# Four-layer graph network on 6,250 nodes: node tables loaded slice by slice, feature sums by way of DRAM

**Profile.** One profiled execution on the slowest core, in us unless ns is written; L12 is line 12 of the kernel. 1 busy time (PEld: TensorE's weight loads), 2 busy tenths in 40 slices (PEclk: granted clock), 3 DMA queues, 4 the chain that ended last, 5 costly groups with the idle time before them and its releaser, 6 DMA issues.

```text
span 3191.6 us, 60095 instructions
## 1 busy us (share of the span) xinstructions
PE 2421.8 (76%) x17774; PEld 1951.0 (61%) x17775; DVE 1531.1 (48%) x3488; ACT 849.1 (27%) x1301; POOL 1404.1 (44%) x1502
## 2 busy tenths in 40 slices
PE   3799999899999943999969994899702077777766
PEld 2677777688688832888858883233201076666654
DVE  5677667533211164333343333788793033333368
ACT  0088888645100042000010000344302000000045
POOL 3522222123000021122214445777777777777775
PEclk9899999999899975999989996899955555555578
DMA  5589999922888716888869996455436354444411
GB/s 155 147 255 292 296 292 292 306 72 68 253 282 283 250 42 198 269 268 266 269 196 284 290 292 183 126 140 136 140 92 181 106 137 105 106 108 107 108 32 29
DMA packets 437653, 594.58 MB, mean 186 GB/s; under 512 B 156263, under 2 KB 286516, under 8 KB 437046
## 3 DMA queue, kind: packets, MB, share of 16 engines
q1 hardware_dynamic: 254379, 386.03, 39.9%
q10 hardware_dynamic: 132995, 132.97, 13.4%
q0 software_dynamic: 50208, 74.70, 9.8%
HBM read 460.05 MB, written 133.83 MB: 186 GB/s over the span
## 4 chain that ended last, share of the span: by engine, by line
PE 41%; POOL 25%; issue 12%; DMA 12%; ACT 4%; DVE 4%; SPq 1%; ACTq 1%; DVEq 0%; POOLq 0%
POOL rows L956 24%; PE ps L1685 22%; DMA slices<-adjacency 3%; PE ps L1565 3%; PE ps L1556 2%; ACT wide L1183 2%; PE ps L1626 2%; ACT slices L1183 2%; DMA x_rows<-yb 2%; PE ps L1751 1%; PE ps L1840 1%; PE ps L1752 1%; DMA adjacency<-wide 1%; DMA rows<-x_rows,src_i 1%; PE ps L1722 1%
## 5 line engine op out<-in xcount | busy, mean ns | idle before, releaser
L956 POOL DMA_INDIRECT rows<-x_rows,src_i x832 | 833.7, 1002 | 255.9 <-issue 248.7
L1685 PE MATMUL ps<-slices,wide 128*128 128x250 f16 x7350 | 827.9, 271 | 43.1 <-DMA slices<-adjacency 43.0
L1685 PEld LDWEIGHTS ps<-slices,wide 128*128 128x128 f16 x7350 | 715.5, 98 | 131.3 <-issue 23.1
L1626 PE MATMUL ps<-sums_b,rows 128*128 128x57 f32 x800 | 195.1, 422 | 232.6 <-DMA rows<-x_rows,src_i 170.5
L1626 PEld LDWEIGHTS ps<-sums_b,rows 128*128 128x128 f32 x800 | 178.2, 328 | 249.2 <-issue 141.5
L991 POOL TENSOR_TENSOR ea_one<-ea,ones 128x64 f32<-128x64 f32 x250 | 125.7, 505 | 413.4 <-DMA ea<-in_edge_attr 374.0
L1565 PE MATMUL ps<-rows,sums_b 128*32 128x128 f32 x2000 | 279.6, 286 | 13.0 <-DMA ea<-in_edge_attr 7.6
L1626 PE MATMUL ps<-sums_b,slices 128*128 128x57 f32 x864 | 205.7, 418 | 72.4 <-DVE sums_b L2347 70.8
L2359 DVE TENSOR_TENSOR wide<-wide,ps 128x57 f32 x416 | 89.2, 214 | 337.3 <-PE ps L1626 308.5
L1565 PEld LDWEIGHTS ps<-rows,sums_b 128*32 128x32 f32 x2000 | 206.5, 114 | 62.5 <-issue 51.2
L1626 PEld LDWEIGHTS ps<-sums_b,slices 128*128 128x128 f32 x864 | 196.2, 332 | 74.0 <-DVE sums_b L2347 70.3
(11 more groups left out here) (388 smaller groups left out, 3545.9 us busy)
## 6 DMA issues: line engine op xcount, KB each, us to landing
slices<-adjacency SPq DMA_DIRECT2D x525, 437.5 KB, 5.4
rows<-in_edge_attr SPq DMA_DIRECT2D x250, 256.0 KB
adjacency<-wide ACTq DMA_DIRECT2D x91, 437.5 KB, 4.1
adjacency<-slices ACTq DMA_DIRECT2D x84, 437.5 KB, 3.7
x_of_edges<-rows SPq DMA_DIRECT2D x108, 256.0 KB, 2.2
slices<-x_of_edges ACTq DMA_DIRECT2D x108, 256.0 KB
rows<-x_rows,src_i POOLq DMA_INDIRECT x832
hT<-src_high ACTq DMA_DIRECT2D x52, 204.0 KB
```

The lines of the kernel that those rows point to most:

```text
L956: pool.indirect_dma_start(out=packed[i][:, c, :], out_offset=None, in_=table, in_offset=bass.IndirectOffsetOnAxis(ap=rows_of, axis=0)).the ...
L1626: mm = pe.matmul(ps_a[i][:, width * h:width * (h + 1)], of[:, n, :], weighted[:, i, n, :, :].rearrange("p h w -> p (h w)"), start=(c == 0) ...
L1685: mm = pe.matmul(ps_d[b], high_low[:, part, QS * s + q, :], slices[:, s, PN * q:PN * (q + 1)], start=(s == 0 and q == 0 and part == 0), st ...
```

**Timings so far.**

- median of 3 runs (lowest to highest): 3206.15 us (3200.6 to 3206.31)
- profiled execution, its span: 3193.23 us, 3191.6 us
- PE, PEld busy: 2421.8 us (76%), 1951.0 us (61%)
- DVE, ACT, POOL busy: 1531.1, 849.1, 1404.1 us
- mean granted clock of PE: 0.826 of full speed
- HBM read, written: 460.05 MB, 133.83 MB

**Task.**

```python
x = layernorm(x + L0(x))   # sum of 128 edge features per target node, then a two-layer MLP
x = layernorm(x + L1(x))   # sum of neighbours x[src], W1, batch norm, relu, W2, batch norm, relu(h + x)
x = layernorm(x + L2(x))   # mean of neighbours, twice: relu(mean @ W1l + x @ W1r), then mean(h) @ W2l + h @ W2r
x = layernorm(x + L3(x))   # attention: softmax over each node's edges, incl. the mean edge attribute of the node
# L3 needs, per node: deg = segment_sum(1, col), loop_attr = segment_sum(edge_attr_16, col) / max(deg, 1)
# and per edge a_edge = edge_attr_16 @ W_edge . att_edge; L2 needs 1 / max(deg, 1)
```

**Modification.**

- The load of a node table is cut into its slices. Each is issued between the row loads of the stage that writes it, once the pairs that hold its rows are stored: in d0 three pairs behind, in d1c two pairs behind, and for d2a after the loads of the second dense product.
- `nsum` is stored to DRAM in d0 and loaded again at the start of d1c. The 13 products run between the transposes of d1c, and ScalarE copies their results instead of VectorE.
- 1/count is made before the last pair of d1c; its broadcast is issued after the first block's loads of the second dense product. The lists of edges are made beside the first block of that product.
- The low parts of the tables are made before the check for uncovered rows.

```diff
@@ -342,6 +343,7 @@
         ps_x = ps[0][:, 0:HEADS * W]
         ps_xn = ps[0][0:1 + EF, 256:256 + W]
         ps_m = ps[7]
+        ps_n = ps[5]
...
         FREED = HALF * RING
         PIECES = -(-N // 512)
         W3_AT = ((0, 1), (2,))
-        SUM_BANKS = 6
...
-            def load_table(k, a):
+            def load_slice(k, a, s):
 
                 if k > 0:
-                    sp.wait_ge(slice_used, SL * NS * k)
-                for s in range(SL):
-                    full = min((s + 1) * QS * P, N // P * P)
-                    to = table[:, s, 0:full - s * QS * P].rearrange("p (q f) -> p q f", f=P)
-                    sp.dma_start(to, a[s * QS * P:full, :].rearrange("(q r) f -> r q f", r=P)).then_inc(slice_in[s], 16)
-                sp.wait_ge(table_zero, k + 1)
-                sp.dma_start(table[0:N % P, SL - 1, (QS - 1) * P:QS * P], a[N // P * P:N, :]).then_inc(slice_in[SL - 1], 16)
+                    sp.wait_ge(slice_used, SL * (NS * k - 1) + s + 1)
+                full = min((s + 1) * QS * P, N // P * P)
+                to = table[:, s, 0:full - s * QS * P].rearrange("p (q f) -> p q f", f=P)
+                if s == SL - 1:
+                    sp.wait_ge(table_zero, k + 1)
+                sp.dma_start(to, a[s * QS * P:full, :].rearrange("(q r) f -> r q f", r=P)).then_inc(slice_in[s], 16)
+                if s == SL - 1:
+                    sp.dma_start(table[0:N % P, s, (QS - 1) * P:QS * P], a[N // P * P:N, :]).then_inc(slice_in[s], 16)
+
+            def pairs_of(s):
+                return min(NP, -(-(s + 1) * QS * P // PN))
+
+            def stored_first(s_, n):
+                for s in range(2):
+                    sp.wait_ge(*s_.stored(s, (n + 1 - s) // 2))
...
-            def load_dense(k, rows_of, s_, free):
+            def last_counts():
+                sp.wait_ge(sums_out, 48)
+                sp.dma_start(rcnt, rcnt_d.unsqueeze(0).to_broadcast([P, N])).then_inc(sums_in, 16)
+
+            def load_dense(k, rows_of, s_, free, ahead=None):
 
                 def body(q, u, b, first):
                     for s in range(SL):
...
+                    if ahead and isinstance(q, int) and q == 0:
+                        ahead()
...
-            load_rows_twice(d0, t["x"])
-            sp.wait_ge(d0.done, NP)
-            stored(d0)
-            for n in range(2):
-                sp.wait_ge(adj_stored[n], 16 * SL * ((NP + 1 - n) // 2))
-            sp.wait_ge(prep_dve, 9)
-            sp.wait_ge(push_zeroed, 16 * 2 * HEADS)
-            load_table(0, x1_d)
-            sp.wait_ge(node_sums, 1 + PIECES)
-            sp.dma_start(sums_d, nsum[0:1 + HEADS, 0:N]).then_inc(sums_out, 16)
+            def load_x(q):
+                sp.dma_start(xb[:, q % 2:q % 2 + 1, :, :], tiles_of(t["x"], q)).then_inc(pair_landed[q % 2], 16)
+
+            def load_xa(q):
+                sp.dma_start(xa[:, q % 2:q % 2 + 1, :, :], tiles_of(t["x"], q)).then_inc(xa_landed[q % 2], 16)
+
+            for q in range(2):
+                load_xa(q)
+            for q in range(NP):
+                if q + 2 < NP:
+                    sp.wait_ge(d0.T, q + 1)
+                    load_xa(q + 2)
+                if q >= 2:
+                    sp.wait_ge(d0.done, q - 1)
+                load_x(q)
+                if q == 4:
+                    sp.wait_ge(node_sums, 1)
+                    sp.dma_start(nsum_d, nsum[:, 0:N]).then_inc(sums_out, 16)
+                if q == 7:
+                    for n in range(2):
+                        sp.wait_ge(adj_stored[n], 16 * SL * ((NP + 1 - n) // 2))
+                    sp.wait_ge(prep_dve, 9)
+                    sp.wait_ge(push_zeroed, 16 * 2 * HEADS)
+                for s in range(SL - 1):
+                    if q == max(8, pairs_of(s) + 3):
+                        stored_first(d0, pairs_of(s))
+                        load_slice(0, x1_d, s)
+            for s in range(SL):
+                if pairs_of(s) + 3 >= NP:
+                    stored_first(d0, pairs_of(s))
+                    load_slice(0, x1_d, s)
             load_dense(0, x1_d, d1a, d1a.T)
-            sp.wait_ge(sums_out, 16)
-            sp.dma_start(cntB[:, :, :], sums_d.rearrange("k (j p) -> j k p", p=TN)).then_inc(sums_in, 16)
             sp.wait_ge(d1a.done, NP)
-            load_rows(d1c, x1_d)
+            for q in range(NP):
+                if q == 0:
+                    sp.wait_ge(sums_out, 16)
+                    sp.wait_ge(d1b.h, H1 * NP)
+                    sp.dma_start(nsum[:, 0:N], nsum_d).then_inc(sums_in, 16)
+                if q == 17:
+                    sp.wait_ge(node_sums, 1 + PIECES)
+                    sp.dma_start(sums_d, nsum[0:1 + HEADS, 0:N]).then_inc(sums_out, 16)
+                if q == 19:
+                    sp.wait_ge(sums_out, 32)
+                    sp.dma_start(cntB[:, :, :], sums_d.rearrange("k (j p) -> j k p", p=TN)).then_inc(sums_in, 16)
+                for s in range(SL - 1):
+                    if q == pairs_of(s) + 2:
+                        stored_first(d1c, pairs_of(s))
+                        load_slice(1, x2_d, s)
+                if q >= 2:
+                    sp.wait_ge(d1c.step, 2 if q == 2 else 7 * q - 13)
+                sp.dma_start(xb[:, q % 2:q % 2 + 1, :, :], tiles_of(x1_d, q)).then_inc(pair_landed[q % 2], 16)
             sp.wait_ge(node_rc, 1)
             sp.dma_start(rcnt_d.rearrange("(j p) -> j p", p=TN), rcB[:, :]).then_inc(sums_out, 16)
-            sp.wait_ge(sums_out, 32)
-            sp.wait_ge(d1c.done, NP)
-            sp.dma_start(rcnt, rcnt_d.unsqueeze(0).to_broadcast([P, N])).then_inc(sums_in, 16)
-            stored(d1c)
-
-            load_table(1, x2_d)
-            load_dense(1, x2_d, d2a, d2a.done)
-            sp.wait_ge(d2a.done, NP)
-            stored(d2a)
-            load_table(2, z_d)
+            for s in range(SL):
+                if pairs_of(s) + 2 >= NP:
+                    stored_first(d1c, pairs_of(s))
+                    load_slice(1, x2_d, s)
+            load_dense(1, x2_d, d2a, d2a.done, ahead=last_counts)
+            for s in range(SL):
+                stored_first(d2a, pairs_of(s))
+                load_slice(2, z_d, s)
             load_dense(2, q_d, d2b, d2b.h)
...
-            pairs(act, norm2, 4)
+            for q in range(NP):
+                norm2(q, q // 2, q % 2, q < 2)
+                k = q - 3
+                if 0 <= k < PIECES:
+                    act.wait_ge(sums_pe, k + 1)
+                    at = slice(512 * k, min(512 * (k + 1), N))
+                    act.activation(nsum[0:1 + HEADS, at], ps[1 + k % SUM_BANKS][0:1 + HEADS, 0:at.stop - at.start], ACT.Copy
+                                   ).then_inc(node_sums, 1)
...
-            for k in range(PIECES):
-                if k >= SUM_BANKS:
-                    pe.wait_ge(node_sums, 1 + k - SUM_BANKS + 1)
-                at = slice(512 * k, min(512 * (k + 1), N))
-                pe.matmul(ps[1 + k % SUM_BANKS][0:1 + HEADS, 0:at.stop - at.start], to_scores[:, :], nsum[:, at], start=True, stop=True
-                          ).then_inc(sums_pe, 1)
...
-            pairs(pe, layer1c, 4)
-
...
-            pe.matmul(ps_m[:, 320:321], ones[:, :], bound[:, 0:1], start=True, stop=True).then_inc(prep_pe, 1)
+
+            def node_scores_of(k):
+                if k == 0:
+                    pe.wait_ge(sums_in, 16)
+                if k >= SUM_BANKS:
+                    pe.wait_ge(node_sums, 1 + k - SUM_BANKS + 1)
+                at = slice(512 * k, min(512 * (k + 1), N))
+                pe.matmul(ps[1 + k % SUM_BANKS][0:1 + HEADS, 0:at.stop - at.start], to_scores[:, :], nsum[:, at], start=True, stop=True
+                          ).then_inc(sums_pe, 1)
+            for q in range(NP):
+                layer1c(q, q // 2, q % 2, q < 2)
+                if 0 <= q - 2 < PIECES:
+                    node_scores_of(q - 2)
+
...
+                if n == 6 and isinstance(t, int) and t == 0:
+                    node_lists()
...
+            scale_products()
             missing_groups(missing2_i)
-            scale_products()
...
-            for k in range(PIECES):
-                v.wait_ge(sums_pe, k + 1)
-                at = slice(512 * k, min(512 * (k + 1), N))
-                v.tensor_copy(nsum[0:1 + HEADS, at], ps[1 + k % SUM_BANKS][0:1 + HEADS, 0:at.stop - at.start]).then_inc(node_sums, 1)
+            low_parts(0)
             uncovered_rows(0)
-            low_parts(0)
...
+            table_parts(1)
...
-            pairs(v, layer1c)
-
-
-            v.wait_ge(sums_in, 16)
+            for q in range(2):
...
             cnt = cntB[:, 0, :]
+            v.wait_ge(sums_in, 32)
             v.tensor_tensor_scan(endB[:, :], ones[0:NT, 0:TN], cnt, 0.0, ALU.mult, ALU.add).then_inc(dve_step, step.up())
             v.tensor_scalar(rcB[:, :], cnt, 1.0, None, ALU.max).then_inc(dve_step, step.up())
-            v.wait_ge(dve_step, step.n)
-            v.tensor_copy(totB[:, :], endB[:, TN - 1:TN]).then_inc(prep_dve, 1)
```

(80 more changed lines are left out.)

**Outcome.** The kernel took 3233.69 us (3230.28 to 3243.74, four runs) against 3203.9 us of the kernel before (3200.6 to 3206.31, four runs): ratio 1.01, 95% interval 1.0077 to 1.0123. It became slower by about 30 us, where 5 us less was forecast, and lies above the stated range.

A forecast was written before the change was run, and what follows sets the result against it. TensorE's stops at three gaps, and a second node stage paced by its stores, were taken as what the change acts on. Gaps give 32 us, six waits cost 27: 5 us off, 3198 us predicted, range 3168 to 3224.

The forecast's parts named there:

- six waits: Second node stage: SyncE waits for pair q-3's store before pair q's row load, 4 to 5 us each, together 27 us.
- the turn of the stores: Second node stage: successive stores on the chain begin 5.97 us apart, two pairs each, and set its pace.
- The products beside the transposes: Second node stage: the score products moved there fit into TensorE's and ScalarE's idle time; no cost given.
- The three gaps: TensorE's stops between node stage and dense product: some 16, about 15 and about 9 us off; 32 us with broadcast stall deducted.
- The broadcast of the reciprocal counts: Moved from second gap to ahead of the second block's loads: 3.2 MB, about 11 us, 8 us of stall.
- The way to the slower side: Each wait costs the full 6 us ring turn and the broadcast stalls the second product 11 us: near 3218 us.

**Why the prediction was wrong.**

The kernel became slower, by a ratio of 1.0100 where 5 us less was forecast, because of two costs: the store and the reload of the feature sums, two slow transfers that row loads waited for, some 25 us, and six waits for stores in the second node stage, some 29 us. With both put right the same kernel ran at a ratio of 0.9931.

- **The step that failed: the trip of the feature sums through DRAM had no price at all.** The forecast looked at the 13 products, found room for them on TensorE and ScalarE, and left out the store and the reload of the 17 x 6,250 sums. These were issued ahead of row loads that the two node stages wait for. In the profile the first node stage grew by 19.5 us and the stretch ahead of the second one by 14.2 us. With each transfer split into 16 rows and one row, and nothing else changed, these fell to 2.2 and 1.9 us, and the ratio to the kernel before fell from 1.0100 to 1.0021, about 25 us. This is one half of the main cause.
- **Why 0.42 MB took about 18 us.** The transfer moved 23.6 GB/s and, while it ran nearly alone, the DMA engines were 0.06 busy, which is what one of sixteen would give; in the first dense product the same engines move 281 GB/s. So nearly all of it seems to have gone through one DMA engine. With the transfer split into 16 rows and one, they were 0.55 busy in the 7 us behind the issue of the reload. Meanwhile other transfers waited: a 125 KB row load took 19 to 22 us, and a store from another queue 16.2 and not 4.9 us. That they wait because they need the same engine is argued, since the profile does not show single engines. With ScalarE issuing the sums the ratio was 1.0090, as slow as the change within the noise. The Trainium skill, "DMA: Bandwidth & Descriptors", section "Why a DMA increments its semaphore by 16 and not by 1", states that a transfer is spread over the largest number of engines up to 16 that divides its slowest dimension on both sides, so 17 rows go to one engine and 16 rows to sixteen. The trace agrees, by the 0.06 and by what the split into 16 and 1 gave back. The section "Issuing engines are not separate DMA queues" of the same page of the Trainium skill states that transfers from all issuers run on the same sixteen engines; the run with ScalarE as issuer agrees.
- **The six waits in the second node stage were right in kind and too small.** The forecast had SyncE wait six times for a store that had not landed before it issues a row load, at 4 to 5 us each, 27 us together, or less if the waits overlapped the turn of the stores that sets the stage's pace. With the slices loaded four pairs behind and not two, the stage fell from 111.1 to 77.3 us: 33.8 us, 5.6 each; the whole kernel gained 0.9%, about 29 us. Behind a slice the row load needs 4.3 to 6.9 us from its issue to its use, and the sum leaves no room for an overlap. This is the other half of the main cause: the gains of the two edits, 0.79% and 0.90%, add to 1.69% when both are made.
- **The products beside the transposes** were said to fit into idle time. They stayed where they were when the stage fell to 77.3 us, so they don't set its pace, and none stands on the chain of waits there. What keeps the stage 8 us above the 69.4 us of before, with both edits, is in transfers: ten stores and one row load take 57.8 us on the chain, eleven stores took 50.1 us before. Which transfers slow the stores is open.
- **The three gaps came out near their forecast.** Forecast 16, 15 and 9 us; measured 17.7 us in the first and 18.9 us in the second (from the last residual add to the product), and 8.8 us in the third: from the end of the last half-layer's matmuls to the third product 29.6 us before (1620.25 to 1649.83) and 20.8 us after (1670.69 to 1691.51).
- **The broadcast of the reciprocal counts** was given 8 us of stall in the second product, ahead of the second block's loads. That product, up to those last matmuls, grew from 357.9 to 366.4 us, so 8.5 us, and the stall lies where it was expected: the first adjacency load behind the broadcast took 15.62 us on the chain of waits. The transfer was moved, not removed.
- **The way to the slower side** was seen in the six waits and the broadcast, but without the trip of the sums; the range ended at 3224 us and the kernel took 3233.69. Its figure of 3218 us is also not what its terms give: 40 us of gaps less 36 us of waits and 11 us of broadcast are 7 us slower, so 3210 us on the 3203 us that 3198 + 5 implies; 3218 counts the broadcast twice, with 8 and with 11 us. The 3203 us stand in no row either; the median shown before was 3206.15.

**What to carry to other kernels.**

A transfer is to be priced by its shape before its bytes: one with 17 rows kept the DMA engines 0.06 busy, and loads and stores of its own queue and of others waited beside it; cutting it into 16 rows and one took 0.79% off this kernel. When loads are drawn forward into a running stage, the wait ahead of each must be over by the time it is reached: two pairs behind, six waits cost 34 us in the stage, four pairs behind next to nothing. A load that is issued in order behind a wait inherits the wait, even where it doesn't need it: here six row loads left SyncE only when a store that they don't read had landed.

**What the runs showed of the hardware that was not expected.**

- A transfer of 17 rows of 25,000 bytes took 18.0 us (23.6 GB/s), and the DMA engines were 0.06 busy in a stretch with little else.
- While such a transfer ran, transfers from other queues waited too: VectorE waited 10.05 us for a row load that SyncE had issued 6.3 us behind ScalarE's reload, and GpSimd's store took 16.2 us against 4.9. In these runs a second queue gave no way past it.
